# Routes multiply the activations, and the down products of the experts add up in PSUM

## What was changed

The routes, turned so that they lie as 16 rows of 128 tokens for each tile, are written to HBM and read back broadcast to all 128 partitions (`rt_all`, in the buffers of the attention weights). That is four writes of 8 KB and four reads that each fill 1 MB of SBUF. A new VectorE job `RM.e` multiplies `acts` by the route of its token, in one instruction of 128x512, and the first `RM` waits for all four tiles. For the first 14 experts `D.e` is one f32 product with the down weights as the stationary side, the 512 tokens as columns, and all 14 add up in one bank. VectorE copies that sum (`SE`), TensorE turns it by four products with the identity (`TA`), which accumulate in the bank where the last two experts' products, made as before, accumulate too. `FY` adds `acc` in two steps, each of which releases two of the four stores. The ring of `glu` and `low` grows from 4 to 7, and all order lists are new. The first down product `D.0` now stands behind `G.9`; it stood ahead of `G.5`. In the attention stage the same jobs stand in a slightly other order, with fewer idle matmuls.

```diff
--- before.py
+++ after.py
@@ order lists @@
 TENSOR_ORDER = """
...
-U.3.1 G.2.1 U.0.2 lg.3 G.3.1 G.0.2 U.1.2 idle.4.4 rT.0 U.2.2 G.1.2 U.3.2 G.2.2 U.4 rT.1 U.5 bi.0 bi.1 G.3.2 rT.2 G.4 rT.3 bi.2
-bi.3 D.0 G.5 D.1 G.6 D.2 U.6 D.3 U.7 G.7 G.8 D.4 U.8 G.9 D.5 U.9 G.10 U.10 D.6 D.7 U.11 D.8 G.11 U.12 G.12 D.9 U.13 D.10 G.13
-U.14 D.11 G.14 D.12 U.15 G.15 D.13 D.14 D.15
...
+lg.3 rT.0 U.0.2 G.0.2 U.1.2 rT.1 bi.0 G.1.2 U.2.2 G.2.2 bi.1 U.3.2 rT.2 idle.4.2 G.3.2 idle.4.4 rT.3 bi.3 U.4 G.4 U.5 bi.2 G.5
+U.6 U.7 G.6 G.7 U.8 U.9 G.8 G.9 D.0 G.10 D.1 D.2 D.3 U.10 G.11 U.11 D.4 D.5 G.12 D.6 U.12 U.13 D.7 G.13 D.8 D.9 U.14 G.14 U.15
+D.10 G.15 D.11 D.12 D.13 D.14 TA D.15
 """.split()

 SCALAR_ORDER = """
...
-RG.1.2 RG.2.2 lexp.3 rT.0 rT.1 GL.0 rT.2 rT.3 GL.1 RG.3.2 GL.2 RG.4 GL.3 RU.4 GL.4 RG.5 RU.5 RG.6 GL.5 RU.6 RG.7 RU.7 GL.6 RU.8
-RG.8 GL.7 GL.8 RG.9 RU.9 GL.9 RG.10 RU.10 RU.11 GL.10 RG.11 GL.11 RG.12 GL.12 RU.12 RU.13 RG.13 RU.14 GL.13 RG.14 GL.14 RU.15
...
+RG.1.2 RG.2.2 RU.2.2 RU.3.2 RG.3.2 rT.2 rT.3 GL.0 RG.4 RU.4 RU.5 GL.1 RG.5 RU.6 RU.7 RG.6 RG.7 GL.2 RG.8 GL.3 RU.8 RG.9 GL.4
+GL.5 RU.9 GL.6 GL.7 RU.10 RG.10 GL.8 GL.9 GL.10 RU.11 RG.11 RU.12 GL.11 RG.12 RG.13 GL.12 RU.13 GL.13 RU.14 RG.14 RU.15 GL.14
 RG.15 GL.15
 """.split()

 VECTOR_ORDER = """
...
-x2n.2 lg.0 x1.3 lo.5 x2n.3 lg.1 cs.0 x2l.3 cs.1 rt.0 lg.2 lg.3 rt.1 cs.2 cs.3 rt.2 bi.0 rt.3 bi.1 AC.0 bi.2 AC.1 bi.3 AC.2 AD.0
-AC.3 AD.1 AD.2 AC.4 AD.3 lo.6 AC.5 AD.4 AC.6 AD.5 AC.7 lo.7 AC.8 AD.6 AD.7 AC.9 AC.10 AD.8 AD.9 AC.11 AD.10 AC.12 AD.11 AC.13
-AD.12 AC.14 AD.13 AC.15 AD.14 AD.15
...
+x2n.2 lg.0 cs.0 x1.3 lg.1 x2n.3 rt.0 lg.2 cs.1 x2l.3 rt.1 cs.2 lg.3 rt.2 cs.3 bi.0 bi.1 rt.3 bi.3 lo.5 AC.0 lo.6 AC.1 RM.0 RM.1
+AC.2 RM.2 AC.3 RM.3 AC.4 AC.5 RM.4 AC.6 RM.5 AC.7 RM.6 AC.8 RM.7 AC.9 lo.7 RM.8 AC.10 RM.9 RM.10 AC.11 RM.11 AC.12 RM.12 AC.13
+RM.13 AC.14 RM.14 AC.15 SE RM.15 bi.2 FY
 """.split()
...
@@ -181,6 +181,9 @@
     if e >= SPLIT:
         return turns(e - 2)
     return turns(e, part) - 2 if SPLIT > 1 and turns(e, part) > 2 else 0
+
+
+LAST = 2
 
 
 class Queue:
@@ -267,9 +270,13 @@
         lsum, lrec, lneg = sb("lsum", [P, NT, 1]), sb("lrec", [P, NT, 1]), sb("lneg", [P, NT, 1])
         rt, rtT = sb("rt", [P, NT, E]), sb("rtT", [E, NT, P])
 
-        RING = 4
-        glu, low, acts = (sb(n, [P, RING, S]) for n in ("glu", "low", "acts"))
-        acc, y_out = sb("acc", [P, NT, D]), sb("y_out", [P, NT, D])
+        RING, ACT_RING = 7, 4
+        glu, low = (sb(n, [P, RING, S]) for n in ("glu", "low"))
+        acts = probs[:, NT].rearrange("p k h q -> p (k h) q")
+        rt_hbm = nc.dram_tensor("rt_hbm", (NT, E, P), F32).ap()
+        rt_all = probs[:, 0:NT].rearrange("p i k h (g q) -> p i (k h g) q", q=P)
+        sums = oT[:, 2, :]
+        acc, y_out = (oT[:, t, :].rearrange("p (i d) -> p i d", d=D) for t in (0, 1))
 
         ps_s = ctx.enter_context(nc.psum_tensor("ps_s", [P, 4, S], F32))
         ps_m = ctx.enter_context(nc.psum_tensor("ps_m", [P, 2, S], F32))
@@ -289,7 +296,7 @@
         max_bank = (ps_m[:, 0, :], ps_m[:, 1, :], ps_s[:, SCORE_BANKS, :])
         MAX_BANKS = len(max_bank)
         x_bank = (ps_x[:], ps_m[:, 1, :])
-        down_bank = (ps_m[:, 0, :], ps_m[:, 1, :], ps_o[:], ps_x[:])
+        sum_bank, last_bank = ps_m[:, 0, :], ps_o
 
 
         x_in = {h: sem(f"x_in_{h}") for h in HALVES}
@@ -316,12 +323,14 @@
             sem(n) for n in ("root_done", "inv_done", "scale_done", "low_w", "biases"))
         high_w = [sem(f"high_w{c}") for c in range(E // 2)]
 
-        gate_mm, up_mm, relu_done, low_done, clip_done, glu_done, act_done, down_mm, acc_done, y_rdy, out_done = (
-            sem(n) for n in ("gate_mm", "up_mm", "relu_done", "low_done", "clip_done", "glu_done", "act_done", "down_mm", "acc_done",
+        gate_mm, up_mm, relu_done, low_done, clip_done, glu_done, act_done, route_done, down_mm, sum_ev, y_rdy, out_done = (
+            sem(n) for n in ("gate_mm", "up_mm", "relu_done", "low_done", "clip_done", "glu_done", "act_done", "route_done", "down_mm", "sum_ev",
                              "y_rdy", "out_done"))
 
         def cols(i):
             return slice(P * i, P * (i + 1))
+
+        rt_out, rt_in = ([sem(f"{n}{t}") for t in range(NT)] for n in ("rt_out", "rt_in"))
 
         block = ctx.enter_context(nc.Block())
 
@@ -341,8 +350,15 @@
             sp.dma_start(dnb_s[:], down_b).then_inc(moe_in, 16)
             sp.dma_start(gub_s[:], gate_up_b).then_inc(moe_in, 16)
             sp.dma_start(dn_s[:], down).then_inc(dn_in, 16)
+            sp.wait_ge(o_ev, NT)
+            for t in range(NT):
+                sp.wait_ge(x_read[t % 2], filled(f"rT.{t}"))
+                sp.dma_start(rt_hbm[TILES[t]], rtT[:, t, :]).then_inc(rt_out[t], 16)
+                for ready in ([t - 1] if 0 < t < NT - 1 else [t - 1, t] if t else []):
+                    sp.wait_ge(rt_out[ready], 16)
+                    sp.dma_start(rt_all[:, TILES[ready]], rt_hbm[TILES[ready]].unsqueeze(0).to_broadcast([P, E, P])).then_inc(rt_in[ready], 16)
             for i in range(NT):
-                sp.wait_ge(y_rdy, i + 1)
+                sp.wait_ge(y_rdy, i // 2 + 1)
                 sp.dma_start(out[P * i:P * (i + 1), :], y_out[:, i, :]).then_inc(out_done, 16)
             sp.wait_ge(out_done, 16 * NT)
 
@@ -667,32 +683,36 @@
                 first_products(e, 0, ps_s[:, e % 2, :], TOKENS[part]).then_inc(gate_mm, 1)
 
             def up(e, part=None):
+                pe.wait_ge(low_w, e // 2 + 1)
                 await_inputs(e, part)
                 if last_of_bank(e, part):
                     pe.wait_ge(low_done, last_of_bank(e, part))
                 first_products(e, 1, ps_s[:, 2 + e % 2, :], TOKENS[part]).then_inc(up_mm, 1)
 
             def down_product(e):
-                pe.wait_ge(act_done, e + 1)
+                pe.wait_ge(route_done, e + 1)
                 if e == 0:
                     pe.wait_ge(dn_in, 16)
                     pe.wait_ge(mx_red, len(BANKS))
-                elif e == 1:
-                    pe.wait_ge(x_read[1], len(X_OF_SIDE[1]))
-                elif e == 2:
+                if e < E - LAST:
+                    pe.first(mm(sum_bank, dn_s[:, e, :], acts[:, e % ACT_RING, :], start=(e == 0), stop=(e == E - LAST - 1))).then_inc(down_mm, 1)
+                    return
+                if e == E - LAST:
                     pe.wait_ge(o_ev, NT)
-                elif e == 3:
-                    pe.wait_ge(x_read[0], len(X_OF_SIDE[0]))
-                if e >= RING:
-                    pe.wait_ge(acc_done, e - RING + 1)
                 for i in range(NT):
-                    last = pe.first(mm(down_bank[e % 4][:, cols(i)], acts[:, e % RING, cols(i)], dn_s[:, e, :], start=True, stop=True))
+                    last = pe.first(mm(last_bank[:, cols(i)], acts[:, e % ACT_RING, cols(i)], dn_s[:, e, :], start=(e == E - LAST and i == 0), stop=(e == E - 1),
+                                    skip_group_check=True))
                 last.then_inc(down_mm, 1)
+
+            def turn_sums():
+                pe.wait_ge(sum_ev, 1)
+                for i in range(NT):
+                    pe.first(mm(last_bank[:, cols(i)], sums[:, cols(i)], ident[:], start=False, stop=False, skip_group_check=True))
 
             stages = {"xt": turn_tokens, "q": queries, "r": queries_swapped, "k": keys, "v": token_values, "K": stack_keys, "pr": stack_pair,
                       "M": maximum, "T": turn_maxima, "S": scores, "V": values, "oT": turn_values, "onT": turn_heads, "y": project,
                       "x2": turn_inputs, "lg": logits, "rT": turn_routes, "bi": bias, "gr": gram, "flip": flip, "spread": spread,
-                      "G": gate, "U": up, "D": down_product, "idle": idle, "keep": keep}
+                      "G": gate, "U": up, "D": down_product, "TA": turn_sums, "idle": idle, "keep": keep}
             for job in TENSOR_ORDER:
                 stage, index = parts(job)
                 stages[stage](*index)
@@ -1008,38 +1028,43 @@
             def bias(t):
                 dve.wait_ge(x_fill[t % 2], filled(f"bi.{t}"))
                 dve.alone()
-                dve.first(v.tensor_tensor(acc[:, t, :], x1[:, t, :], x_bank[t % 2][:, 0:D], ALU.subtract)).then_inc(x_read[t % 2], 1)
+                dve.first(v.tensor_tensor(acc[:, TILES[t], :], x1[:, t, :], x_bank[t % 2][:, 0:D], ALU.subtract)).then_inc(x_read[t % 2], 1)
 
             def gated(e):
 
+                if e == 0:
+                    dve.wait_ge(o_ev, NT)
                 dve.wait_ge(glu_done, e + 1)
                 dve.wait_ge(clip_done, e + 1)
-                if e >= RING:
-                    dve.wait_ge(down_mm, e - RING + 1)
-                dve.first(v.scalar_tensor_tensor(out=acts[:, e % RING], in0=low[:, e % RING], scalar=LIMIT + 1.0, in1=glu[:, e % RING],
+                if e >= ACT_RING:
+                    dve.wait_ge(down_mm, e - ACT_RING + 1)
```

(76 more changed lines are left out.)

## What the kernel has to compute

```python
logits = x @ router_w + router_b                       # [tokens, 16]
topv, topi = jax.lax.top_k(logits, 4)
topw = jax.nn.softmax(topv, axis=-1)
scores = einsum('tk,tke->te', topw, one_hot(topi))     # the routes, 0 for 12 of 16 experts
gu = einsum('th,ehf->tef', x, gate_up_proj) + gate_up_bias
gate = minimum(gu[..., ::2], 7.0)
up = clip(gu[..., 1::2], -7.0, 7.0)
act = (up + 1.0) * gate * sigmoid(gate * 1.702)        # [tokens, 16, 128 features]
expert_out = einsum('tei,eih->teh', act, down_proj) + down_bias
out = x1 + einsum('te,teh->th', scores, expert_out)
```

## Where the time went without the edit

| what | before |
|---|---|
| time, median of 3 executions | 111.5 us (111.45 to 111.61) |
| the profiled execution's own time | 111.44 us |
| its span on the slowest core | 109.9 us (109.1 to 109.9 on the 8 cores) |
| TensorE busy | 100.7 us, 92% of the span |
| VectorE busy | 88.9 us, 81% |
| ScalarE busy | 80.5 us, 73% |
| GpSimd busy | 61.6 us, 56% |
| TensorE share of the chain that ended last | 82% |
| granted TensorE clock, mean | 0.991 to 1.0 on the 8 cores |

### Profiler output for the unedited kernel

One profiled execution on the slowest core, in us unless ns is written; L12 is line 12 of the kernel. 1 busy time (PEld: TensorE's weight loads), 2 busy tenths in 40 slices (PEclk: granted clock), 3 DMA queues, 4 the chain that ended last, 5 costly groups with the idle time before them and its releaser, 6 DMA issues.

```text
span 109.9 us, 2296 instructions; the slowest of 8 cores (109.1 to 109.9 us)
## 1 busy us (share of the span) xinstructions
PE 100.7 (92%) x782; PEld 64.2 (58%) x782; DVE 88.9 (81%) x264; ACT 80.5 (73%) x165; POOL 61.6 (56%) x72
## 2 busy tenths in 40 slices
PE   4959989999999999999999998999999999999840
PEld 1425857864773556544444866746776685766730
DVE  0367999999968695938869877888999879999880
ACT  4011577678973789999992899998998998998700
POOL 6942000004020496998476923599499999978600
PEclk9999999999999999999999999999999999999999
DMA  1789998700000000000000000000000000000003
GB/s 48 82 255 322 368 286 267 303 21 3 6 0 0 0 0 6 0 3 0 0 0 0 6 0 0 3 0 6 0 0 0 0 0 6 3 0 3 0 0 96
DMA packets 2748, 5.74 MB, mean 52 GB/s; under 512 B 672, under 2 KB 2096, under 8 KB 2480
## 3 DMA queue, kind: packets, MB, share of 16 engines
q1 hardware_dynamic: 2736, 5.60, 17.4%
HBM read 5.33 MB, written 0.26 MB: 51 GB/s over the span
## 4 chain that ended last, share of the span: by engine, by line
PE 82%; DVE 5%; DMA 4%; ACT 3%; issue 2%; POOL 0%; SPq 0%; DVEq 0%; ACTq 0%
PE ps_s L636 19%; PE ps_o L568 9%; PE ps_s L554 8%; PE ps_m L689 7%; PE ps_m L528 5%; PE ps_s L507 4%; DMA X<-x 4%; PE ps_x L689 4%; PE ps_s L528 3%; PE ps_m L526 2%; PE ps_o L689 2%; PE ps_o L644 2%; PE ps_x L540 2%; PE ps_x L621 2%; PE ps_s L526 1%
## 5 line engine op out<-in xcount | busy, mean ns | idle before, releaser
L426 POOL TENSOR_SCALAR low<-low 128x512 f32<-128x512 f32 x16 | 26.9, 1679 | 7.0 <-ACT low L800 6.1
L756 ACT ACTIVATE probs<-ps_s 128x512 f32<-128x512 f32 x40 | 21.6, 601 | 1.6 <-PE ps_s L554 1.2
L411 POOL TENSOR_SCALAR_AFFINE_SELECT probs<-probs 128x512 f32<-128x512 f32 x16 | 10.4, 662 | 21.4 <-ACT probs L756 21.3
L636 PE MATMUL ps_s<-x2hl,gu_hi 128*128 128x512 f16 (+2 forms) x96 | 20.9, 308 | 0.5 <-ACT low L800 0.3
L939 DVE TENSOR_REDUCE negmax<-ps_m 128x1 f32<-128x512 f32 (+3 forms) x30 | 18.0, 634 | 2.9 <-PE ps_m L528 2.8
L791 ACT ACTIVATE glu<-ps_s,gate_b,w_neg 128x512 f32<-128x512 f32 (+2 forms) x24 | 15.1, 635 | 1.1 <-PE ps_s L636 1.0
L800 ACT ACTIVATE low<-ps_s,up_b,w_neg 128x512 f32<-128x512 f32 (+2 forms) x24 | 14.8, 636 | 0.7 <-PE ps_s L636 0.5
L636 PE MATMUL ps_s<-x2hl,gu_lo 128*128 128x512 f16 (+2 forms) x48 | 14.5, 308 | 0.0
L401 POOL TENSOR_SCALAR gu_hi<-gu_s,w_scale 128x512 f16<-128x512 f32 x8 | 12.9, 1620 | 1.8 <-DVE w_scale L924 1.6
L554 PE MATMUL ps_s<-Qs,Ks 128*128 128x512 bf16 x40 | 13.6, 380 | 0.0
L1019 DVE SCALAR_TENSOR_TENSOR acts<-low,glu 128x512 f32<-128x512 f32 x16 | 11.7, 733 | 1.5 <-POOL low L426 0.9
(11 more groups left out here) (174 smaller groups left out, 188.6 us busy)
## 6 DMA issues: line engine op xcount, KB each, us to landing
gu_s<-gate_up SPq DMA_DIRECT2D x1, 2048.0 KB, 15.3
...
```

The lines of the kernel that those rows point to most:

```text
L426: pool.first(g.tensor_scalar(low[:, e % RING], low[:, e % RING], 2 * LIMIT, None, ALU.min)).then_inc(clip_done, 1)
L636: last = pe.first(mm(bank[:, at], w[:, e, which, :], x2hl[:, xp, at], start=(k == 0), stop=(k == 2)))
L756: act.first(a.activation(probs[:, slot(t, j), kk, half, :], ps_s[:, s % SCORE_BANKS, :], ACT.Exp)).then_inc(exp_done, 1)
```

## On the chip

The edit cost 10.5% of the run time.

| what | after the change |
|---|---|
| time, median of 3 executions | 122.89 us (122.65 to 123.78) |
| against the kernel before | 1.1049 times its 111.5 us (95% interval 1.0976 to 1.1122) |
| span of the profiled execution, slowest core | 121.1 us (119.3 to 121.1 on the 8 cores) |
| TensorE, VectorE, ScalarE, GpSimd busy | 103.8, 87.0, 80.4, 59.1 us |
| granted TensorE clock, mean | 0.954 to 0.971 on the 8 cores |

The change costs 11.4 us, far above the forecast range. The slices of the page after, each 3.03 us long, answer to the earlier trace rows; PEclk is the granted clock in tenths, and the row under it the busy share of the DMA engines in tenths.

What follows compares the result with a forecast made beforehand. Late routes (near 85 us), then 22 us of VectorE work and the last down product, were to end at 108.1 us, about 2 us behind 106.1; less 0.5 us at the end, 1.3 us more: 112.8 us (110.3 to 115.2).

Steps and rivals of the forecast that it cites:

- deeper rings: Expert stage: the deeper rings were to give back perhaps a little time, with no size given.
- The routes complete near 85 us: Trip through HBM: write, landing and 4 MB of broadcast reads take 11.4 us at 368 GB/s, starting near 74 us.
- The writes stand in the same queue as the reads: Trip through HBM: route writes share the queue with the broadcast reads, a reason for expecting complete routes near 85 us.
- 22 us of VectorE work follow, then the last down product: After the routes: 16 multiplications, 14 products, copying and low weights to 107 us; last down product of 1.1 ends at 108.1.
- One multiplication for each expert costs 0.68 us and saves VectorE 7 us in all: Expert stage, VectorE: 0.68 us replaces 1.12 us of route and sum per expert, 7 us less over 16, mostly off the path.
- TensorE's own work: Expert stage after the routes: 12 products of 0.65, 16 of 0.89 and the turning, 22.9 us, to 107.9 us.
- The turning: TensorE, expert stage: turning the sums adds about 0.9 us.
- Two final additions instead of four give back 0.5 us: End of the kernel: two final additions in place of four return some 0.5 us.

## Looking back

### Why the prediction was wrong

The direction was right, and the time of 112.8 us (110.3 to 115.2 us) was wrong: it is 122.9 us. The main cause of the measured outcome is the trip of the routes through HBM. With its writes, its reads and the wait for them taken out, and nothing else, the kernel took 114.4 us, so the trip is 8.5 of the 11.4 us. Of the 10.1 us between the forecast and the measurement, 5.2 us are the routes, which were complete later than forecast, and 4.0 us the work behind them, which took longer. Another 0.7 us were to come back from fewer final additions and deeper rings, and were not seen.

**The routes complete near 85 us.** This is the step that failed first. I took the fullest slice of the first loads in the page before, 368 GB/s, for 4 MB of reads and got 11.4 us, starting near 74 us. The reads began at 74.4 us, and they moved 273 GB/s over 15.3 us with the DMA engines 0.94 full; the first multiplication started at 90.2 us. The six busy slices of the same first loads average 300 GB/s (255, 322, 368, 286, 267, 303), so the page before already held a better rate, by which the trip takes 14 us and ends near 88 us. A peak slice is no rate for 11 us. But bytes over a rate were not the whole price: with half the bytes in as many packets the reads still took 13.3 us. The Trainium skill ("SBUF — State Buffer", section "SBUF: two separate sides") gives about 358 GB/s from HBM for each core; the trace stayed below that in this stretch, with 273, and the measurement decides.

**The writes stand in the same queue as the reads.** True (the last 8 KB took 8.5 us to land) but not what mattered. With the writes issued on ScalarE's queue four cores issued the last read 2.4 to 4.1 us earlier, and it landed no earlier; the kernel took 123.7 us. Nor does it help to send less in smaller packets: half the bytes took 13.3 us for 15.3, and the kernel 122.1 us. What these 4 KB packets cost is only known in part. With a row of its own in HBM for each partition, in place of one row for all, the first multiplication came 2 to 3 us earlier and the kernel took 120.4 us.

**22 us of VectorE work follow, then the last down product.** This step failed too. I had 23.1 us from the complete routes to the end of the last down product. It was 27.1 us (90.2 to 117.3 us). I had put nothing for the clock. TensorE stood idle from 83.6 us, its granted clock fell to 0.50 (1.2 GHz), and the products of the first microseconds behind the wait ran at that level: the first down product took 2.04 us. With TensorE filled during the wait by products whose results nobody uses, the seven cores on which the clock stayed at 1.00 went from the first multiplication to the end of the span in 28.4 or 28.5 us, against 29.9 to 30.9 us on the same cores. On one of them the last down product then ended 24.6 us after the first multiplication, and VectorE was busy 22.9 of the first 23.1 us. So the limit was the one forecast, with 23.1 us for the 22, once the clock is taken out. Several of its multiplications and gated products took 1.0 to 1.1 us for the 0.68 us forecast, which the sum had not counted on either. That the clock falls when the engine idles is also what the Trainium skill states ("TensorE: Matmul & The Clock Gate", section "What's actually happening").

**One multiplication for each expert costs 0.68 us and saves VectorE 7 us in all.** The median was 0.685 us, so the single price was right, and the saving was not. In the kernel without the trip the multiplication averaged 0.82 us and the gated product (the product of gate and up) 0.77 us: 25.5 us for 16 experts, against 16 x (0.73 + 1.12) = 29.6 us before, hence 4.1 us less. Besides, a VectorE step that used to follow the down product now comes before it. Under the old order lists and without the trip, the new arithmetic took 115.7 us, and without the multiplication 112.6 us, so there this step costs 3.1 us. In the traces of these kernels gated products that start beside a clip of GpSimd take about 1.1 us for 0.69. The additions that the change removed, four for an expert, read the product from PSUM and took 0.33 to 0.35 us each, never more. The Trainium skill ("SBUF — State Buffer", section "Who interferes with whom") states that a VectorE instruction with two inputs in SBUF contends with a GpSimd instruction that reads SBUF, and one with at most one such input, outside the two-port modes, does not. By that rule the change put a second contending instruction into each expert. The traces agree in direction, for in the kernel without the trip the multiplications averaged 0.82 us and not 0.68. They do not agree with a full block, which the same section states, since a gated product of 1.10 us ended before the clip beside it did. Nor does contention explain all of the 3.1 us. Under the old lists the gated products averaged 0.94 us with the multiplications and 0.92 us without them, the multiplications themselves 0.71 us, and GpSimd's clips 1.60 and 1.51 us. Against multiplications of 0.68 us and the shorter clips that is some 2 us in all for 16 experts, if every one of these delays lay on the path, and in the kernel before the clips averaged 1.70 us. What is left is the longer way from the gated product to the down product, with each engine bound to the order of its list. How the 3.1 us divide was not tested.

**TensorE's own work.** Right in the main: a gate or up product still takes 0.65 us, and a down product of 512 columns 0.86 us for the 0.89 us of its four parts. The turning took 1.16 us for the 0.9 us forecast.

**Two final additions instead of four give back 0.5 us.** Not seen: from the end of the last down product to the end of the span pass 3.8 us, before (106.1 to 109.9 us) as after (117.3 to 121.1 us). Ahead of it the copy of the sum (0.69 us), the turning (1.16 us) and the last down product (0.91 us) follow each other. Under the old lists and without trip and multiplication the kernel still took 112.6 us, 1.1 us over the kernel before.

**The new order lists** cost nothing against the old ones, as far as was tried. Without the trip the new ones took 114.4 us, and the old ones 115.7 us. They set the first down product behind ten experts' gate and up products, which was too few: the routes came 6.6 us after those were done (83.6 and 90.2 us).
